# A fused adapter-and-recurrence kernel: batch 0's activations transposed on TensorE, loads and prologue slots in another order

## The chip, the cores and the metric

The kernel runs on one core of a Trainium2 chip. The metric is device time in microseconds of one execution, the median of several runs. Before the change three runs gave 1871.04 to 1874.75 us, median 1872.74.

## The reference

Sixteen batches `x[m]` of 512x512 numbers go through four residual stages. The last one is recurrent: batch `l` is its time step.

```python
x = x + lap(x)            # zX, zY: second differences, zR: x*(1-x), coefficients per batch
x = x + adapter1(x)       # z = relu(x @ Wd + bd); y = x + z @ Wu + bu; LN(y)*g + b
x = x + adapter2(x)       # the same form; each batch picks its weights by an id
h = gelu(x @ W1 + b1)     # 512 -> 2048
phi = LN((LN(h) * g1 + be1) @ W2 + b2)     # 2048 -> 512; the outer LN has g2, be2
s = (1 - a[l]) * s + a[l] * phi[l]         # every fourth step: s = LN(gelu([s, s_two_before] @ Wt + bt))
out[l] = x + s
```

## The kernel before, in words

A batch is four tiles of 128 rows (`j` = 0 to 3, each with 512 columns). TensorE multiplies in fp16 with three products for each block of the contraction: every fp32 operand is held as a high half (a cast by ScalarE) and a low half (the rest, one scalar_tensor_tensor of VectorE, line 769 through the helper `stt`). Weights are scaled by 256 and split once, at the start: W1 in four pieces (`w1s`, events W1), W2 in four (`w2s`, events LH for the high and LO for the low halves), the pair of weights of each adapter for each batch (`wraw` to `ws`, events CW; the biases in `ubs`, events UA and UB).

A matmul needs its activations with the contracted dimension on the partitions, so they have to be transposed. `T t m j` does it for tile `j` of batch `m`: `t` = 0 in front of adapter 1, 1 in front of adapter 2 (both into `ft`), 2 in front of W1 (into `x3t`), 3 and 4 for the mix. ScalarE casts into `hl`, VectorE writes the low half beside it, and SP issues one DMA transpose (line 429) that lands in `ft` or `x3t`. Hidden tiles are transposed by DMA as well (line 436, `late<-late`).

The main loop is 256 slots, 16 for a batch. In slot `q` TensorE does up block `q` (12 matmuls of 128x512 against a quarter of W1, line 1019, and one for the bias, line 1021) and down block `q` - 2 (12 matmuls against W2, line 1033). Up block `q` waits for the low half of hidden tile `q` - 2; the first four down blocks wait for the pieces of W2, LO 0 to LO 3. The front of the next batch is done in the same slots: laps, both adapters, transposes. Nine slots ahead of slot 0 (-9 to -1) prepare weights and bring batch 0 through its front.

Every engine walks the table `SLOT` in order and issues its part of each event; nothing is moved at run time, so an instruction that waits holds up all that stands behind it on its engine. The events that matter here:

- LP and L0: a lap of one tile, the first stage. For batch 0 VectorE does it alone but for one pass of ScalarE (`first_lap`, line 932); later POOL does four passes (line 509, `x`, `lh`, `lh`, `la`) and VectorE the last two.
- XG: POOL adds the LN bias (`xr<-x,vec`, `xr<-xr,late`).
- D and U: the two matmuls of an adapter (lines 1000, and 1070 with 1072). Behind U comes what the text calls a normalisation chain: on VectorE `y<-fp,xr`, batch_norm_stats, aggregate, `y<-y,tiny,vec`; two small steps of POOL for the root (`tiny<-tiny`); on VectorE `xr<-y,tiny,xr`.
- CS, CA, CB, CM: a sum over W2 with the weights be1 and g1 of the inner LN. These come as `brow`, which TensorE transposes first (BG, line 1041).
- CE, CG and CP: W2 is scaled by g1 and its mean is taken off, chunk by chunk: chunks 0 to 7 by VectorE (CE, the centring), chunks 8 to 15 scaled by ScalarE (CG) and brought to mean zero by POOL (CP, the subtraction, `wts<-wts,rows`).
- LX: SP loads x for the next batch (line 369); LV, LU, LR: bias and weights of an adapter.

Batch 0's front before slot 0 is laid out by the table `FRONT` (line 73) and `place_first` (line 81). PSUM banks of `fp` go round in threes (`BANK`, line 169).

Of the kernel before, what the change touches and what calls it, by code (L numbers as in the profile page):

```python
# [5 lines left out]
ALU = mybir.AluOpType  # L6
# [66 lines left out]
FRONT = (  # L73
    dict(l=-8, t0=-7, d0=-6, u0=-5, t1=-4, d1=-3, u1=-2, t2=-1),
    dict(l=-7, t0=-5, d0=-4, u0=-3, t1=-2, d1=-1, u1=0, t2=1),
    dict(l=-5, t0=-3, d0=-2, u0=-1, t1=0, d1=1, u1=2, t2=3),
    dict(l=-3, t0=-1, d0=0, u0=1, t1=2, d1=3, u1=4, t2=5),
)


def place_first():
    for j, f in enumerate(FRONT):
        SLOT[f["l"] - 1].append(("LP", 0, j))
        SLOT[f["l"]].append(("L0", 0, j))
        SLOT[f["t0"]].extend([("T", 0, 0, j), ("XG", 0, 0, j)])
        SLOT[f["t1"]].append(("T", 1, 0, j))
        SLOT[f["t1"] + 1].append(("XG", 1, 0, j))
        SLOT[f["t2"]].append(("T", 2, 0, j))
        SLOT[f["u0"]].append(("U", 0, 0, j))
        SLOT[f["u1"]].append(("U", 1, 0, j))  # L90
    for j, f in enumerate(FRONT):
        SLOT[f["d0"]].append(("D", 0, 0, j))
        SLOT[f["d1"]].append(("D", 1, 0, j))


def place_lap(m):
# [35 lines left out]
for _c, _events in {-2: [("CS", 14), ("CS", 15)], -1: [("CB",)]}.items():  # L132
    SLOT[_c].extend(_events)
place_first()
# [8 lines left out]
for _c, _events in {  # L143
    -8: [("CW", 0), ("W2L", 1)], -7: [("W1", 0), ("UA", 0), ("W2L", 2)],
    -6: [("UB", 0), ("W1", 1), ("LR", 1), ("W1L", 3), ("W2L", 3), ("BG",)],
    -5: [("CW", 1), ("LU", 1)] + [("CS", c) for c in range(4)],
    -4: [("UA", 1), ("W1", 2), ("B1",)] + [("CS", c) for c in range(4, 9)],
    -3: [("UB", 1), ("LV", 1), ("LR", 2)] + [("CS", c) for c in range(9, 14)],
    -2: [("W1", 3), ("CA",)],
    -1: [("CM",)] + [("CG", c) for c in range(8, 12)] + [("CE", c) for c in range(4)] + [("CP", c) for c in range(8, 12)] + [("LH", 0)],  # L150
    0: [("LO", 0)] + [("CG", c) for c in range(12, 16)] + [("CE", c) for c in range(4, 8)] + [("CP", c) for c in range(12, 16)] + [("LH", 1)],
    1: [("LO", 1), ("LH", 2)], 2: [("LO", 2), ("LH", 3), ("SI",)], 3: [("LO", 3)],
    5: [("SB",)],
    9: [("WTL", 0)], 11: [("WT", 0)], 12: [("WTL", 1)], 15: [("WT", 1)], 16: [("B2L",)], 18: [("B2",)],
}.items():
    SLOT[_c].extend(_events)
# [11 lines left out]
BANK_USE = find(("D", "U"))  # L168
BANK = {e: i % 3 for i, e in enumerate(BANK_USE)}
# [17 lines left out]
def build(nc, x, zx, zy, zr, id1, id2, alpha, dn_w1, dn_b1, up_w1, up_b1, ln_g1, ln_b1,  # L187
# [6 lines left out]
    with ExitStack() as ctx:  # L194
# [41 lines left out]
        ident = sb("ident", [32, 32])[:, :]  # L236
# [52 lines left out]
        raw_ld, vec_ld, ubr_ld = sem("raw_ld"), sem("vec_ld"), sem("ubr_ld")  # L289
# [69 lines left out]
        def _(sp):  # L359
# [42 lines left out]
            def turn(t, m, j):  # L402
# [3 lines left out]
                if t < 2:  # L406
                    dst = ft_of(t, m)[:, :, :, j * P:(j + 1) * P]
                    if (t, m) == (0, 1):
                        sp.wait_ge(s_wsl, 2)
                    elif (t, m) == (1, 1):  # L410
                        sp.wait_ge(dn_done, down_of(1, 0, j))
                    elif (t, m) != (0, 0):
                        sp.wait_ge(dn_done, down_of(0, m, j) if t else down_of(1, m - 1, j))
                elif t == 2:
                    dst = x3t[:, :, :, j * P:(j + 1) * P]
                    if m == 0:
                        sp.wait_ge(s_w1l, NT)
                    else:
                        sp.wait_ge(w1_done, 16 * (m - 1) + FB * (j + 1))
# [19 lines left out]
            def event(e):  # L439
# [13 lines left out]
                if e[0] == "SI":  # L453
                    sp.wait_ge(s_wsl, 1)
                    sp.dma_start(s, rows_of(s_init)).then_inc(s_sld, 16)
# [33 lines left out]
            sp.dma_start(b1_raw, spread(b1).to_broadcast([2, F])).then_inc(s_b1ld, 16)  # L489
            for n, t in enumerate((b2, g2, be2, gt)):  # L490
                sp.dma_start(rows[:, n], spread(t).to_broadcast([P, D])).then_inc(s_rows, 16)
# [15 lines left out]
        def _(pool):  # L507
# [9 lines left out]
            def event(e):  # L517
# [65 lines left out]
            def lap(m, r):  # L583
# [3 lines left out]
                pool.wait_ge(tlo_done, TURN[0, m - 1, r] + 1)  # L587
# [10 lines left out]
            for row in (ones, b1r):  # L598
# [10 lines left out]
                               pattern=[[-1, 32]], channel_multiplier=1).then_inc(s_cst, 1)  # L609
# [17 lines left out]
        def _(act):  # L627
# [20 lines left out]
            def event(e):  # L648
                if e[0] == "W2L":
                    load_w2(e[1])  # L650
                if e[0] == "W1":
# [6 lines left out]
                if e[0] == "B1":  # L658
                    act.wait_ge(s_b1ld, 16)
                    act.wait_ge(s_cst, 11)  # L660
                    copy(b1r[0:2], b1_raw, s_b1m, scale=wsm[0:2])
                if e[0] == "BG":
                    act.wait_ge(s_bgt, 1)
                    copy(bg1.rearrange("p c v -> p v c"), fp[:, 3, 0:32].rearrange("p (v c) -> p v c", v=2), s_bg1)
# [87 lines left out]
            for k in range(NT - 1):  # L752
                act.dma_start(w1_raw[k], w1[k * P:(k + 1) * P, :]).then_inc(s_w1ld[k], 16)
            load_w2(0)
# [12 lines left out]
        def _(dve):  # L767
# [67 lines left out]
            def event(e):  # L835
# [146 lines left out]
        def _(pe):  # L982

            def take(e):

                i = BANK_USE.index(e)
                if i >= 3:
                    last = BANK_USE[i - 3]
                    if last[0] == "D":
                        pe.wait_ge(zlo_done, DOWN[last[1:]] + 1)  # L990
                    else:
                        pe.wait_ge(yf_done, UP[last[1:]] + 1)
# [13 lines left out]
            def up_block(q):  # L1006
# [3 lines left out]
                if fc == 0:  # L1010
                    wait_turn(pe, 2, l, j)
                if q == 0:
                    pe.wait_ge(s_w1l, NT)
                    pe.wait_ge(s_b1, 1)
# [23 lines left out]
            def event(e):  # L1038
                if e[0] == "BG":
                    pe.wait_ge(s_brow, 32)  # L1040
                    pe.transpose(fp[:, 3, 0:32], brow[:, :], ident).then_inc(s_bgt, 1)
# [9 lines left out]
                if e[0] == "CB":  # L1051
                    pe.wait_ge(s_cs, 1)
                    for n, bank in enumerate((phi[:, 1], fp[:, 3])):
                        mm = pe.matmul(bank, ident[0:2, n:n + 1].to_broadcast([2, P]), sums, start=True, stop=True)
                    mm.then_inc(s_csum, 1)
                if e[0] == "D":
                    _, y_, m, j = e
                    w, cols, src = 2 * m + y_, tile_cols(j), ft_of(y_, m)
                    for i in range(NT) if j is None else (j,):
                        wait_turn(pe, y_, m, i)  # L1060
# [65 lines left out]
```

## Time and profile before

| | |
|---|---|
| median of three runs | 1872.74 us |
| profiled execution, its own time | 1874.01 us |
| span in the profile | 1872.0 us |
| TensorE busy | 1716.3 us, 92% |
| VectorE busy | 1358.9 us, 73% |
| ScalarE, POOL busy | 788.8 us, 835.1 us |

The profile numbers lines by the kernel before. PE is TensorE, PEld its weight loads, DVE VectorE, ACT ScalarE, POOL GpSimd, SPq the DMA issues of SyncE. An entry of the timeline may merge several instructions of one kind (x4), and its length then goes from the first to the last. In the names `late` is a work area that holds many tiles at different times, `wts` holds two pieces of W2 at the start.

### The profile page before, as it was taken

The numbers are of one execution on the slowest core, as the hardware profiler recorded it, in microseconds if no ns is written. First come the engines' busy times: TensorE is split into PE (matmuls) and PEld (weight loads), VectorE is DVE, ScalarE is ACT, GpSimd is POOL, SyncE is SP. The second block draws the span as 40 slices with busy tenths as digits, with TensorE's granted clock in tenths as the row PEclk, the third lists the DMA queues.
The fourth block names the chain that finished last, engine by engine and source line by source line (L and its number), as shares of the span: only waits on it lengthen the run. The fifth ranks groups of instructions, "written<-read, shape, count | busy, mean of one in ns | idle before, by whom it ended". The sixth has DMA issues, their size and how long they took to land.

```text
span 1872.0 us, 25553 instructions
## 1 busy us (share of the span) xinstructions
PE 1716.3 (92%) x7805; PEld 759.7 (41%) x7805; DVE 1358.9 (73%) x2036; ACT 788.8 (42%) x1780; POOL 835.1 (45%) x1068
## 2 busy tenths in 40 slices
PE   1658879999999999999999999999999999999997
PEld 0223334443444444444444444444444444444443
DVE  4787668788676877868676786868678686867433
ACT  2354434444434344444344434445444444444332
POOL 2274345444444644445444454545444453543212
PEclk9879989999999999999999999999999999999999
DMA  8335655655546465565646455565645556555422
GB/s 282 85 64 129 140 124 111 138 113 111 123 89 137 106 129 108 106 132 113 141 97 139 86 103 129 113 147 119 134 92 99 119 110 141 108 108 101 85 55 52
DMA packets 563988, 216.22 MB, mean 116 GB/s; under 512 B 516328, under 2 KB 532744, under 8 KB 561162
## 3 DMA queue, kind: packets, MB, share of 16 engines
q1 hardware_dynamic: 560732, 207.23, 52.3%
q10 hardware_dynamic: 3120, 7.37, 1.1%
q8 instruction: 62, 1.02, 0.2%
q14 instruction: 74, 0.61, 0.1%
HBM read 71.91 MB, written 16.78 MB: 47 GB/s over the span
## 4 chain that ended last, share of the span: by engine, by line
PE 37%; DVE 25%; issue 13%; POOL 13%; DMA 7%; ACT 4%; SPq 1%; DVEq 0%; POOLq 0%; ACTq 0%
PE hp L1019 14%; PE phi L1033 13%; POOL tiny L509 5%; DMA late<-late 5%; DVE late L769 5%; PE fp L1090 4%; DVE tiny L804 4%; DVE y L769 3%; DVE xr L769 3%; POOL lh L509 3%; DVE hl L769 2%; PE fp L1000 2%; POOL x L509 2%; POOL la L509 2%; ACT hl L629 2%
## 5 line engine op out<-in xcount | busy, mean ns | idle before, releaser
L1033 PE MATMUL phi<-w2s,late 128*128 128x512 f16 x3072 | 713.5, 382 | 38.3 <-DMA late<-late 37.8
L1019 PE MATMUL hp<-w1s,x3t 128*128 128x512 f16 x3072 | 709.9, 381 | 24.2 <-DVE late L769 22.3
L509 POOL TENSOR_TENSOR tiny<-tiny 128x1 f32<-128x1 f32 x544 | 272.6, 501 | 879.5 <-DVE tiny L773 626.1
L1033 PEld LDWEIGHTS phi<-w2s,late 128*128 128x128 f16 x3072 | 299.3, 99 | 417.6 <-DMA late<-late 58.8
L1019 PEld LDWEIGHTS hp<-w1s,x3t 128*128 128x128 f16 x3072 | 298.8, 98 | 398.3 <-DVE late L769 35.0
L637 ACT ACTIVATE hp<-hp 128x512 f32<-128x512 f32 x256 | 148.9, 582 | 423.4 <-PE hp L1021 422.8
L629 ACT ACTIVATE hl<-xr 128x512 f16<-128x512 f32 x128 | 80.5, 629 | 360.2 <-DVE xr L769 360.2
L769 DVE SCALAR_TENSOR_TENSOR late<-hp,late 128x512 f16<-128x512 f32 x256 | 174.5, 682 | 69.3 <-ACT late L643 69.1
L769 DVE SCALAR_TENSOR_TENSOR xr<-y,tiny,xr 128x512 f32<-128x512 f32 x128 | 172.3, 1346 | 71.1 <-POOL tiny L509 71.1
L629 ACT ACTIVATE late<-hp 128x512 f16<-128x512 f32 x256 | 153.0, 598 | 57.4 <-DMA late<-late 50.2
L643 ACT ACTIVATE late<-hp 128x512 f16<-128x512 f32 x256 | 151.4, 591 | 0.0
L769 DVE SCALAR_TENSOR_TENSOR y<-fp,xr 128x512 f32<-128x512 f32 x128 | 87.7, 685 | 63.1 <-PE fp L1072 62.8
L769 DVE SCALAR_TENSOR_TENSOR la<-x,coef,la 128x512 f32<-128x512 f32 x64 | 65.7, 1027 | 79.1 <-POOL la L509 79.0
L769 DVE SCALAR_TENSOR_TENSOR hl<-xr,hl 128x512 f16<-128x512 f32 x128 | 106.2, 830 | 16.2 <-ACT hl L629 8.8
L1000 PE MATMUL fp<-ft,ws 128*128 128x512 f16 (+1 forms) x396 | 84.0, 363 | 35.8 <-DMA ft<-hl 35.8
L509 POOL TENSOR_TENSOR xr<-x,vec 128x512 f32<-128x512 f32 x64 | 97.3, 1522 | 40.0 <-DMA vec<-in_L_cond_ln_b 22.6
L509 POOL TENSOR_TENSOR lh<-xin 128x510 f32<-128x510 f32 x120 | 114.6, 973 | 0.0
L509 POOL TENSOR_TENSOR xr<-xr,late 128x512 f32<-128x512 f32 x52 | 67.9, 1306 | 103.2 <-DVE late L769 85.7
L1072 PE MATMUL fp<-ws,zs 128*128 128x512 f16 x372 | 103.2, 387 | 0.0
L769 DVE SCALAR_TENSOR_TENSOR y<-y,tiny,vec 128x512 f32<-128x512 f32 x124 | 96.8, 780 | 4.4
L1021 PE MATMUL hp<-b1r,ones 128*128 128x512 f16 x256 | 97.0, 379 | 0.0
L769 DVE SCALAR_TENSOR_TENSOR zs<-fp,zs 128x512 f16<-128x512 f32 (+1 forms) x38 | 22.8, 600 | 98.9 <-ACT zs L629 98.9
(122 smaller groups left out, 1709.2 us busy)
## 6 DMA issues: line engine op xcount, KB each, us to landing
xin<-in_x SPq DMA_DIRECT2D x16, 1024.0 KB
out<-xr SPq DMA_DIRECT2D x48, 256.0 KB, 3.0
wraw<-in_L_cond_W SPq DMA_DIRECT2D x32, 256.0 KB, 2.8
xin<-in_x SPq DMA_DIRECT2D x32, 252.0 KB
wraw<-in_L_cond_down_w SPq DMA_DIRECT2D x16, 256.0 KB, 2.7
wraw<-in_L_cond_up_w SPq DMA_DIRECT2D x16, 256.0 KB, 3.4
vec<-in_L_cond_ln_g SPq DMA_DIRECT2D x16, 256.0 KB, 3.9
vec<-in_L_cond_ln_b SPq DMA_DIRECT2D x16, 256.0 KB, 4.7
```

Of the source, the lines that this page charges most:

```text
L509: pool.tensor_tensor(out_, a, b, op).then_inc(done, 1)
L629: act.activation(out_, in_, ACT.Copy, scale=scale).then_inc(done, 1)
L637: act.activation(h, h, ACT.Gelu, scale=1.0 / WS, accum_out=hst[:, n % 2, 0, fc:fc + 1])\
L643: act.activation(hs[:, b, 1], h, ACT.Square, accum_out=hst[:, n % 2, 1, fc:fc + 1]).then_inc(sq_done, 1)
L769: dve.scalar_tensor_tensor(out_, a, sc, b, op0, op1).then_inc(done, 1)
L804: dve.bn_stats(bn, y[:, :]).then_inc(bnf_done, 1)
L1000: last = pe.matmul(out_, lhs(u, a), rhs(v, b), start=(q == 0 and t == 0), stop=(q == n - 1 and t == 2))
L1019: pe.matmul(h, x3t[:, u, k, j * P:(j + 1) * P], w1s[:, v, k, cols], start=(k == 0 and u == 0 and v == 0), stop=False)
L1021: pe.matmul(h, ones[:, 0], b1r[:, cols], start=False, stop=True).then_inc(w1_done, 1)
L1033: last = pe.matmul(phi[:, n % 2], ht[:, q % 4, u, k], w2s[:, v, NT * fc + k], start=(fc == 0 and k == 0 and t == 0), stop=(fc == FB - 1 an ...
L1072: last = pe.matmul(bank, zs[:, u, j * P:(j + 1) * P], ws_of(w)[:, v, 1], start=False, stop=(u == 1))
L1090: last = pe.matmul(fp[:, 3], left, wts[:, v, NT * h + k], start=False, stop=(h == 0 and k == NT - 1 and t == 2))
```

## The change

Batch 0 no longer uses T. A new event `X t j` takes its place: TensorE transposes the fp32 tile in four blocks of 128x128 against an identity into one bank of `fp`; ScalarE casts the bank into the high half of `ft` or `x3t`, VectorE writes the low half. Twelve DMA transposes and the passes through `hl` for batch 0 go. XG and later laps wait for the transpose on TensorE where they waited for the low half.

Loads: the ids go ahead of x; W1's first three pieces and W2's first are asked for in slot -8, behind ScalarE's first lap; adapter 2's LN vectors at once; the four row vectors from slot -4; x for batch 1 in slot 0 (before: slot -2). W2's first two pieces change places. b1 comes in two halves.

The table of slots -9 to 6 is written out event by event. With it the last lap of batch 0 moves behind X 2 0, batch 1's laps and the first transposes of batch 1 start one slot later. Banks go round in fours where X or batch 0 use them.

```diff
-FIRST = {1: (1, 2, 3, 4), 2: (-3, -2, 0, 1)}
+FIRST = {1: (2, 3, 4, 5), 2: (-3, -2, 0, 1)}
...
-    b += 2 * (m == 1)
+    b += 3 * (m == 1)
...
     at(8, ("LV", 2 * m + 1), ("LU", 2 * m + 1), ("CW", 2 * m + 1))
+    b = 16 * (m - 1) + 2 * (m == 1)
...
-    for r, c in enumerate((15, 16, 17, 18) if m == 1 else (7, 8, 14, 15)):
+    for r, c in enumerate((16, 17, 18, 19) if m == 1 else (7, 8, 14, 15)):
...
+for _c, _events in {
+    -9: [("LP", 0, 0)],
+    -8: [("WL", 0), ("WL", 1), ("WL", 2), ("W2L", 0)],
+    -7: [("L0", 0, 0), ("CW", 0), ("LP", 0, 1), ("UA", 0), ("W2L", 1)],
...
+    1: [("XG", 0, 0, 3), ("X", 1, 2), ("CB",), ("CM",), ("D", 1, 0, 2), ("LH", 0)] + chunks("CE", 0, 4)
+       + chunks("CG", 8, 12) + chunks("CP", 8, 12),
...
+    6: [("X", 2, 3)],
+}.items():
...
+for _i, _e in enumerate(find(("D", "U", "X"))):
+    BANK[_e] = _i % (4 if _e[0] == "X" or _e[2] == 0 else 3)
...
-            load_x(0)
             for n, t in enumerate((id1, id2)):
                 sp.dma_start(ids[:, n], spread(t)).then_inc(s_ids, 16)
+            load_x(0)
...
+                if e[0] == "X":
+                    t, j = e[1:]
+                    act.wait_ge(tr_done, CROSS[t, j] + 1)
...
+                    copy(cross_dst(t, j, 0), cross_bank(t, j), xhi_done)
...
+                if e[0] == "X":
+                    t, j = e[1:]
+                    dve.wait_ge(xhi_done, CROSS[t, j] + 1)
+                    stt(cross_dst(t, j, 1), cross_bank(t, j), 1.0, cross_dst(t, j, 0), ALU.mult, ALU.subtract, xlo_done)
...
+                    for k in range(NT):
+                        last = pe.transpose(bank[:, k * P:(k + 1) * P], turn_src(t, 0, j)[:, k * P:(k + 1) * P], ident)
+                    last.then_inc(tr_done, 1)
```

TensorE, from the start of the program, before (`fp<-ident,brow` is BG, 1000 is D, 1070 and 1072 are U, 1048 is CS):

```order
L1000 MATMUL fp<-ft,ws 128x128 x12
L1041 MATMUL fp<-ident,brow 128x32
L1070 MATMUL fp<-ubs,ones 128x512
L1072 MATMUL fp<-ws,zs 128x512 x3
L1048 MATMUL phi<-late,bg 2x512 x4
L1000 MATMUL fp<-ft,ws 128x128 x12
```

and now (1079 is X, 1026 D, 1112 and 1114 U):

```order
L1070 MATMUL hp<-ident,brow 128x32
L1079 MATMUL fp<-ident,x 128x128 x4
L1026 MATMUL fp<-ft,ws 128x128 x12
L1079 MATMUL fp<-ident,x 128x128 x4
L1112 MATMUL fp<-ubs,ones 128x512
L1114 MATMUL fp<-ws,zs 128x512 x3
L1026 MATMUL fp<-ft,ws 128x128 x12
L1079 MATMUL fp<-ident,xr 128x128 x4
```

The transpose of brow has moved ahead of everything, and the transposes of tiles 0 and 1 stand between it and the adapter's matmuls.

ScalarE around the preparation of W2, before (`wts<-wts,bg` is CG, the scaling; `w2s<-late` is LH; `la<-xin` is LP; `hp,tiny<-hp` is the gelu of a hidden tile):

```order
L747 ACTIVATE la<-xin,coef 128x512
L629 ACTIVATE wts<-wts,bg 128x512 x4
L629 ACTIVATE w2s<-late 128x2048
L629 ACTIVATE hl<-xr 128x512
L637 ACT_TABLE_LOAD
L637 ACTIVATE hp,tiny<-hp 128x512
```

and now (`x3t<-fp` and `ft<-fp` are the casts of X; 725 and the `zs` cast behind it are D):

```order
L644 ACTIVATE x3t<-fp 128x4x128
L773 ACTIVATE la<-xin,coef 128x512
L652 ACTIVATE hp,tiny<-hp 128x512
L644 ACTIVATE late<-hp 128x512
L658 ACTIVATE late,tiny<-hp 128x512
L644 ACTIVATE ft<-fp 128x4x128
L725 ACTIVATE fp<-fp,tiny 128x128
L644 ACTIVATE zs<-fp 128x128
L644 ACTIVATE w2s<-late 128x2048
L644 ACTIVATE wts<-wts,bg 128x512 x4
L773 ACTIVATE la<-xin,coef 128x512
```

The cast of W2's first piece now stands ahead of the scaling of chunks 8 to 11, and the first lap of batch 1 ahead of the second gelu.

POOL, from the additions of batch 0 to the first subtraction, now (`xr<-x,vec` and `xr<-xr,late` are XG, `tiny<-tiny` the small steps of a normalisation chain):

```order
L519 TENSOR_TENSOR tiny<-tiny 128x1 x2
L519 TENSOR_TENSOR xr<-x,vec 128x512
L519 TENSOR_TENSOR tiny<-tiny 128x1 x2
L519 TENSOR_TENSOR xr<-xr,late 128x512
L519 TENSOR_TENSOR xr<-x,vec 128x512
L519 TENSOR_TENSOR tiny<-tiny 128x1 x2
L519 TENSOR_TENSOR xr<-xr,late 128x512
L519 TENSOR_TENSOR tiny<-tiny 128x1 x4
L519 TENSOR_TENSOR x<-xin 128x512
```

Behind the small steps of each of the first three chains an addition now follows at once; before, the first two additions stood ahead of the first chain.

## Rows read from the trace of the kernel before

**Rows 1.** Busy us by stretch: PE, PEld, DVE, ACT, POOL; clock, DMA, GB/s.

```profile
12.80:172.40 159.60, 87.17 (x361) 35.51 (x362) 118.97 (x150) 64.51 (x110) 64.12 (x60) 0.86 0.54 140
...
12.80:84.40 71.60, 30.66 (x101) 9.82 (x102) 46.05 (x61) 21.32 (x29) 13.07 (x12) 0.89 0.61 188
...
272.30:1872.00 1599.70, 1546.06 (x7097) 689.24 (x7095) 1171.14 (x1784) 681.94 (x1583) 720.42 (x934) 1.00 0.53 112
```

**Rows 2.** Timeline of TensorE: start, length, engine, line, operation, what it waited for.

```profile
87.81 2.76 PE L1019 MATMUL hp<-w1s,x3t 128*128 128x512 f16 x12 [1.70 <-DMA x3t<-hl]
...
166.22 2.75 PE L1019 MATMUL hp<-w1s,x3t 128*128 128x512 f16 x12
...
172.48 2.75 PE L1019 MATMUL hp<-w1s,x3t 128*128 128x512 f16 x12
```

**Rows 3.** Chain of waits in order of time: start, length, what.

```profile
4.27 6.26 DMA ids<-in_itok_B
...
24.33 11.34 DMA ft<-hl
...
51.31 15.15 issue
```

**Rows 4.** DMA issues by line: sizes, and us from issue to landing.

```profile
ft<-hl SPq DMA_TRANSPOSE x124, 3.1
...
brow<-in_L_cond_g SPq DMA_DIRECT2D x1, 8.0 KB, 7.3
```

**Rows 5.** Timeline of all engines, 0 to 75 us.

```profile
12.85 0.69 DVE L936 TENSOR_TENSOR x<-xin 128x512 f32<-128x512 f32 x1
...
15.63 0.75 DVE L769 SCALAR_TENSOR_TENSOR x<-lh,coef,la 128x512 f32<-128x512 f32 x1
...
22.00 1.06 ACT L629 ACTIVATE ws<-wraw 128x1024 f16<-128x1024 f32 x1 [8.01 <-DMA wraw<-in_L_cond_up_w]
...
35.75 1.44 PE L1000 MATMUL fp<-ft,ws 128*128 128x128 f16 x12 [35.75 <-DMA ft<-hl]
...
37.12 0.31 PE L1041 MATMUL fp<-ident,brow 32*128 32x32 f32 x1
...
46.17 0.68 DVE L769 SCALAR_TENSOR_TENSOR y<-fp,xr 128x512 f32<-128x512 f32 x1
...
49.12 0.75 DVE L769 SCALAR_TENSOR_TENSOR xr<-y,tiny,xr 128x512 f32<-128x512 f32 x1 [0.51 <-POOL tiny L509]
...
58.82 0.67 DVE L769 SCALAR_TENSOR_TENSOR hl<-x,hl 128x512 f16<-128x512 f32 x1
```

**Rows 6.** Timeline of all engines, 75 to 142 us.

```profile
79.24 0.33 PEld L1054 LDWEIGHTS fp<-late,ident 2*128 2x128 f32 x1 [0.52 <-issue]
...
79.86 1.14 POOL L509 TENSOR_TENSOR tiny<-tiny 128x1 f32<-128x1 f32 x2 [10.09 <-DVE tiny L773]
...
80.98 1.26 POOL L509 TENSOR_TENSOR xr<-xr,late 128x512 f32<-128x512 f32 x1
...
81.11 1.68 DVE L769 SCALAR_TENSOR_TENSOR xr<-y,tiny,xr 128x512 f32<-128x512 f32 x1 [0.51 <-POOL tiny L509]
...
86.30 2.74 DVE L769 SCALAR_TENSOR_TENSOR late<-late,bg,rows 128x512 f32<-128x512 f32 x4
...
87.41 2.55 ACT L629 ACTIVATE wts<-wts,bg 128x512 f32<-128x512 f32 x4
...
89.86 1.90 ACT L629 ACTIVATE w2s<-late 128x2048 f16<-128x2048 f32 x1
...
96.32 7.89 POOL L509 TENSOR_TENSOR wts<-wts,rows 128x512 f32<-128x512 f32 x4
...
111.48 0.68 DVE L769 SCALAR_TENSOR_TENSOR late<-hp,late 128x512 f16<-128x512 f32 x1
...
136.36 1.26 POOL L509 TENSOR_TENSOR x<-xin 128x512 f32<-128x512 f32 x1
...
139.62 1.71 POOL L509 TENSOR_TENSOR la<-la,xin 128x512 f32<-128x512 f32 x1
```

More of the change, by code:

```diff
@@ L142 @@
     place_mix(_n)
[L143 to L156, printed above, removed]
+for _c, _event in {9: ("WTL", 0), 11: ("WT", 0), 12: ("WTL", 1), 15: ("WT", 1), 16: ("B2L",), 18: ("B2",)}.items():
+    SLOT[_c].append(_event)
 def find(kinds):
@@ L167 @@
 SHIFT = {e[1:]: i for i, e in enumerate(find(("XG",)))}
-BANK_USE = find(("D", "U"))
-BANK = {e: i % 3 for i, e in enumerate(BANK_USE)}
+CROSS = {e[1:]: i for i, e in enumerate(find("X"))}
+BANK, LAST_IN = {}, {}
+_users = {}
+for _i, _e in enumerate(find(("D", "U", "X"))):
+    BANK[_e] = _i % (4 if _e[0] == "X" or _e[2] == 0 else 3)
+    LAST_IN[_e] = _users.get(BANK[_e])
+    _users[BANK[_e]] = _e
 def down_of(y, m, j):
@@ L317, in wait_turn, with wait_vec, cross_dst, cross_bank @@
                 eng.wait_ge(xt_ld[(i - 1) % 2], 16 * ((i - 1) // 2 + 1))
+        def wait_vec(eng, w):
+            if w == 1:
+                eng.wait_ge(vec1_ld, 32)
+            else:
+                eng.wait_ge(vec_ld, max(w, 1) * 32)
+        def cross_dst(t, j, u):
+            return (ft if t < 2 else x3t)[:, u, :, j * P:(j + 1) * P]
+        def cross_bank(t, j):
+            return fp[:, BANK["X", t, j]].rearrange("p (k q) -> p k q", k=NT)
         def rows_of(ap):
@@ L415, in turn @@
                     dst = x3t[:, :, :, j * P:(j + 1) * P]
[L416 to L419, printed above, removed]
+                    sp.wait_ge(w1_done, 16 * (m - 1) + FB * (j + 1))
                 elif t == 3:
@@ L445, in event @@
                     load_up(e[1])
+                if e[0] == "RW":
+                    for n, t in enumerate((b2, g2, be2, gt)):
+                        sp.dma_start(rows[:, n], spread(t).to_broadcast([P, D])).then_inc(s_rows, 16)
                 if e[0] == "W1L":
@@ L488, in _ @@
                 sp.dma_start(brow[16 * n:16 * n + 16], t.rearrange("(c p) -> c p", p=P)).then_inc(s_brow, 16)
-            sp.dma_start(b1_raw, spread(b1).to_broadcast([2, F])).then_inc(s_b1ld, 16)
-            for n, t in enumerate((b2, g2, be2, gt)):
-                sp.dma_start(rows[:, n], spread(t).to_broadcast([P, D])).then_inc(s_rows, 16)
+            for n in range(2):
+                sp.dma_start(b1_raw[n], spread(b1[n * F // 2:(n + 1) * F // 2]).to_broadcast([2, F // 2]))\
+                    .then_inc(s_b1ld, 16)
+            load_vec(1)
             for g in sorted(SLOT):
@@ L528, in event @@
                         free_xr(m, j)
+                    elif m == 0:
+                        pool.wait_ge(tr_done, CROSS[1, j] + 1)
                     else:
@@ L586, in lap @@
                     pool.wait_ge(xin_ld, (m + 1) * 112)
-                pool.wait_ge(tlo_done, TURN[0, m - 1, r] + 1)
+                if m == 1:
+                    pool.wait_ge(tr_done, CROSS[0, r] + 1)
+                else:
+                    pool.wait_ge(tlo_done, TURN[0, m - 1, r] + 1)
                 pool.wait_ge(xg_done, SHIFT[0, m - 1, r] + 1)
@@ L658, in event @@
                 if e[0] == "B1":
-                    act.wait_ge(s_b1ld, 16)
+                    act.wait_ge(s_b1ld, 32)
                     act.wait_ge(s_cst, 11)
-                    copy(b1r[0:2], b1_raw, s_b1m, scale=wsm[0:2])
+                    for n in range(2):
+                        copy(b1r[0:2, n * F // 2:(n + 1) * F // 2], b1_raw[n], s_b1m, scale=wsm[0:2])
                 if e[0] == "BG":
                     act.wait_ge(s_bgt, 1)
-                    copy(bg1.rearrange("p c v -> p v c"), fp[:, 3, 0:32].rearrange("p (v c) -> p v c", v=2), s_bg1)
+                    copy(bg1.rearrange("p c v -> p v c"), hp[:, 0, 0:32].rearrange("p (v c) -> p v c", v=2), s_bg1)
                 if e[0] == "CG":
@@ L984, in take @@
             def take(e):
[L986 to L992, printed above, removed]
+                last = LAST_IN[e]
+                if last is not None:
+                    count, of = {"D": (zlo_done, DOWN), "U": (yf_done, UP), "X": (xlo_done, CROSS)}[last[0]]
+                    pe.wait_ge(count, of[last[1:]] + 1)
                 return fp[:, BANK[e]]
@@ L1010, in up_block @@
                 if fc == 0:
-                    wait_turn(pe, 2, l, j)
+                    if l == 0:
+                        pe.wait_ge(xlo_done, CROSS[2, j] + 1)
+                    else:
+                        wait_turn(pe, 2, l, j)
                 if q == 0:
                     pe.wait_ge(s_w1l, NT)
-                    pe.wait_ge(s_b1, 1)
+                    pe.wait_ge(s_b1, 2)
                 wait(pe, lo_done, q - 1)
@@ L1040, in event @@
                     pe.wait_ge(s_brow, 32)
-                    pe.transpose(fp[:, 3, 0:32], brow[:, :], ident).then_inc(s_bgt, 1)
+                    pe.transpose(hp[:, 0, 0:32], brow[:, :], ident[0:32, 0:32]).then_inc(s_bgt, 1)
+                if e[0] == "X":
+                    t, j = e[1:]
+                    if t == 0:
+                        pe.wait_ge(l0x, j + 1)
+                    else:
+                        pe.wait_ge(xn_done, UP[t - 1, 0, j] + 1)
+                    bank = take(e)
+                    for k in range(NT):
+                        last = pe.transpose(bank[:, k * P:(k + 1) * P], turn_src(t, 0, j)[:, k * P:(k + 1) * P], ident)
+                    last.then_inc(tr_done, 1)
                 if e[0] == "CS":
@@ L1058, in event @@
                     w, cols, src = 2 * m + y_, tile_cols(j), ft_of(y_, m)
-                    for i in range(NT) if j is None else (j,):
-                        wait_turn(pe, y_, m, i)
+                    if m == 0:
+                        pe.wait_ge(xlo_done, CROSS[y_, j] + 1)
+                    else:
+                        for i in range(NT):
+                            wait_turn(pe, y_, m, i)
                     pe.wait_ge(wc_lo, w + 1)
```

85 lines of the change are left out of this document (42 added, 43 removed), and 3 rows, old and new, of the table c.

## The prediction

> **What bounds the kernel now.** I read the busy times by stretch first [rows 1]. From 272 us to the end TensorE works 1546.06 of 1599.7 us at a granted clock of 1.00, so there the time is the length of TensorE's own list: a lead that the change has won by then is kept to the end, one for one, and nothing is won behind it. From 12.8 to 172.4 us TensorE works 87.17 of 159.6 us, VectorE 118.97. This start-up is where the kernel can gain, and VectorE has most of its work. Where the start-up ends stands in TensorE's timeline, the second view [rows 2]: the first matmul of slot 0 stands at 87.81, slot 7 starts at 166.22, slot 8 at 172.48. I measure the change by these starts; a slot that TensorE alone sets takes 172.48 - 166.22 = 6.26.
>
> Why VectorE, with 46.05 us of work ahead of slot 0, needs 71.6 for it (the window 12.8 to 84.4) is told by the third, the chain of waits [rows 3]: one DMA transpose, 24.33 to 35.67, holds up the first matmul; a stretch of 15.15 us behind 51.31 belongs to the next transposes and what waits for them. A transpose lands 3.1 us after its issue in the median [rows 4]; the first one, among the loads, took 11.34. So 25.6 us of VectorE's time ahead of slot 0 are waits, and DMA is at the end of most of them.
>
> **The change, part by part.**
>
> *Transposes.* Twelve DMA transposes go (three for each of batch 0's four tiles); twelve X events come. ScalarE's cast and VectorE's low-half pass stay, now reading PSUM. A low-half pass takes 0.67 from SBUF (58.82) [rows 5] and 0.68 from PSUM (111.48) [rows 6], so these edits cost nothing. The Trainium skill (VectorE: DVE Perf Modes, the section on the TRN2 errata) gives a PSUM source a fixed part of 120 cycles against 58 for an SBUF source; an estimate from that page is 0.065 us more for each of twelve passes, 0.8 us in all. The two rows show 0.01, and I go by them; with the page's figure the sum below would end 0.8 us later.
>
> New on TensorE are 48 fp32 transposes of 128x128, which this trace does not show. Nearest rows: the transpose of 32 rows takes 0.31 for 32 columns (37.12) [rows 5]; a load of 128 fp32 columns takes 0.33 (79.24) [rows 6]; an f16 matmul of 128 columns 1.44/12 = 0.12 (35.75) [rows 5]. From below: 0.12 each, 0.5 for an X. From above: 0.33 + 4 x 0.31 = 1.57 each, 6.3 for an X, if the 0.31 grew with the columns. I take 0.37 each, 1.5 for an X, since 0.31 for so few columns must be mostly fixed. TensorE has 72 idle us up to slot 8 to put them in; they count only where VectorE stands waiting for the result.
>
> *Loads.* The ids go ahead of x, and three loads of W1 and the first of W2 wait until ScalarE's first lap. Before, SP waited 6.26 us for the ids behind x [rows 3], and ScalarE stood 8.01 us for the weights that they pick, until 22.00 [rows 5]; asked for some 6 us sooner, these now come before they are wanted. VectorE's first lap began at 12.85. It should not be later now, with less beside its loads; nor is it before 10, since a load takes 7.3 us here (brow) [rows 4] and the coefficients are computed behind it. I take 11. Against this, the transpose of brow is now the first thing on TensorE, ahead of X(0,0). Asked for 6 us sooner, near 10.5, brow comes near 18, and VectorE, free at 16.5 behind a lap and two conversions, waits some 3 us. The load of x for batch 1 is now asked for in slot 0, behind the last lap of batch 0; 10 us later it is there, near 76, ahead of the subtraction below that POOL must do behind it.
>
> *To slot 0.* VectorE does the same work ahead of slot 0, except that one of batch 0's four laps comes behind it: 12.85 to 16.38, 3.53 us [rows 5]. A normalisation chain took 46.17 to 49.87, 3.70 us, where POOL had nothing behind its two small steps; where POOL went straight on to the next addition (80.98), VectorE's last pass took 1.68 in place of 0.75 [rows 6]. The new order puts such an addition behind two chains more: +1.86. Work: 46.05 - 3.53 + 1.86 = 44.4. Waits: 3 for brow, 1 each where ScalarE converts adapter 2's weights and the last of W1 just ahead of VectorE, 2 for hand-overs: 7, between 3 and 15 (more than half of today's 25.6). So slot 0 starts at 11 + 44.4 + 7 = 62.4, **25.4 us sooner**.
>
> *From slot 0 to the W2 chunks.* Here lead is given back. VectorE then has the lap (3.53), a chain (3.70), X(2,1) with 1.5 on TensorE and two passes of 0.68 (2.86), a short copy (0.68), a chain beside POOL (3.70 + 0.93), X(1,2) (2.86), two short passes (1.36) and the centring of four chunks (2.74): 62.4 + 22.4 = 84.8. Behind it ScalarE now does the cast LH(0), 1.90, before it scales chunks 8 to 11, 2.55/4 = 0.64 for the first; before, the scaling came first [rows 6]. POOL's subtraction can start at 87.3 in place of 96.32: **9.0 sooner**.
>
> *POOL's row.* From there POOL has, in order: subtraction 7.89, a lap of batch 1 (136.36 to 141.33) 4.97, an addition 1.26, two small steps 1.14, subtraction 7.89, lap 4.97, small steps 1.14, lap 4.97 [rows 6]. That is 34.2, and twice it must wait for VectorE's lap and the first half of a chain, 3.5 each: 41.2, where the kernel before took 141.33 - 96.32 = 45.0. POOL's last lap ends at 128.5, **12.8 sooner**. The low halves of W2, which the down blocks wait for, and the last tile's transposes for slot 6 come behind this lap.
>
> *To slot 8.* Before, 172.48 - 141.33 = 31.2 us lay between. The lap stands one slot later now, so one slot of 6.26 less lies between, but X(2,3) in slot 6 adds 1.5: 26.4. Slot 8 starts at 154.9, **17.6 sooner**.
>
> *Behind slot 8* the instructions are the old ones, and the stalls there stay. Only adapter 2's last transpose for batch 1 stands one slot nearer to the matmul that reads it: 3.1 us to land leaves TensorE to wait 0 to 3; I take 1. Sum: 17.6 - 1 = 16.6. The profiled execution took 1874.0 us, 1.3 above the median of the three runs; 1874.0 - 16.6 = **1857**.
>
> **The rivals.** *VectorE stays nearly full.* The waits of the written-out order may be fewer than I find. If VectorE works 95% of the time from 11 us until its 118.97 us ahead of slot 8 are done, slot 8 starts at 11 + 125 = 136: 36 sooner, 1838. For it: every X takes the place of a wait, and the table gives each engine its place event by event. Against: over the same work it now reaches 118.97/159.6 = 75% [rows 1], and POOL's row stays beside it.
>
> *The lead is given back.* The W2 preparation may start no sooner than 96.32: then POOL's row and slot 8 stand about 5 us ahead at best, 1869. It decides when the stretch from slot 0 to the chunks grows by 9, say by x of batch 1 landing 20 us after its request, since ScalarE's lap stands ahead of the second gelu in its queue.
>
> *Dear transposes: slower.* If an fp32 transpose costs 1.0 us and not 0.37, each X costs 4.0. Twelve times 2.5 more on VectorE's path is 30 us; the lead of 16.6 turns into 13 us of loss: 1887. The point is 16.6/12 + 1.5 = 2.9 for an X, 0.72 for one. For it: 0.31 for 32 columns times four is 1.24. Against: 0.12 for 128 f16 columns, and half the X lie beside other VectorE work.
>
> That the change does not do what it says is excluded: the order shows the twelve X and no transposes of batch 0 on the queue.
>
> **How the numbers follow.** Forecast 0.62 (1846 to 1867, from the bounds on waits and the start); VectorE nearly full 0.16 (1830 to 1846); given back 0.13 (1867 to 1875); dear transposes 0.07; anything else 0.02, slower. The range 1836 to 1869 holds the forecast, two thirds of the second and a good part of the third, about 8 in 10. What a measurement can tell from no change is 0.2%, 3.7 us: faster is below 1869.0. That is 0.62 + 0.16 + 0.08 = 0.86 for faster; 0.05 of the third is within; 0.09 is slower.
>
> **What would show it.** Right: slot 0 near 62, POOL's first subtraction near 87, its last lap of batch 1 ending near 128, slot 8 near 155, an X at 1 to 2 us on TensorE, and the same 1546 busy us in the last 1600. Wrong: VectorE's lead at slot 0 under 15, transposes over 0.7 each, or a new wait of TensorE behind slot 8 that takes the lead.

## The result, and the profile after

Twenty runs of the changed kernel have a median of 1867.95 us, twenty of the kernel before 1872.55; the ratio is 0.9972, 95% interval [0.9965, 0.9979]. One slow run of each, 2068.44 and 6435.83 us, is left out of the ratio. So the kernel is faster, clear of the noise but by 0.3% only: about 5 us where 16.6 were forecast. The profiled execution took 1865.19 us (span 1863.4), 2.8 under its median; the one of before lay 1.5 above its own (1872.55), so the two profiles stand some 4 us further apart than the medians.

The windows of the changed kernel, in the columns of [rows 1]:

```profile
12.80:172.40 159.60, 113.73 (x482) 50.46 (x483) 126.81 (x159) 70.44 (x123) 73.48 (x70) 0.89 0.46 131
172.40:272.30 99.90, 74.54 (x303) 31.14 (x302) 62.33 (x96) 37.61 (x79) 34.68 (x45) 0.86 0.54 121
...
272.30:1863.40 1591.10, 1541.25 (x7070) 687.28 (x7068) 1166.15 (x1778) 680.50 (x1577) 721.93 (x934) 1.00 0.53 112
```

Up to 172.4 us TensorE and VectorE both did more than before. In the next 100 us both did less than in the kernel before, which had 83.07 and 67.84 us of work there: what was won was lost in this stretch. Behind it the time is TensorE's list, as before: from slot 20 (266.50) to the end TensorE works 1547.05 of 1596.90 us. TensorE's timeline says where the lead went, with slots 0, 8, 12, 13 and 20 and the matmul D(1,1) of adapter 2 for batch 1 (line 1026), which stands in slot 12:

```profile
64.52 2.76 PE L1048 MATMUL hp<-w1s,x3t 128*128 128x512 f16 x12
...
155.45 2.75 PE L1048 MATMUL hp<-w1s,x3t 128*128 128x512 f16 x12
...
185.98 2.75 PE L1048 MATMUL hp<-w1s,x3t 128*128 128x512 f16 x12 [0.38 <-DVE late L792]
201.09 5.28 PE L1026 MATMUL fp<-ft,ws 128*128 128x512 f16 x12 [12.14 <-DVE ws L792]
...
209.00 2.75 PE L1048 MATMUL hp<-w1s,x3t 128*128 128x512 f16 x12
...
266.50 2.75 PE L1048 MATMUL hp<-w1s,x3t 128*128 128x512 f16 x12
```

And the kernel before, from the same view, slots 12, 13 and 20:

```profile
201.87 2.75 PE L1019 MATMUL hp<-w1s,x3t 128*128 128x512 f16 x12
204.68 2.75 PE L1000 MATMUL fp<-ft,ws 128*128 128x512 f16 x12
...
209.89 2.76 PE L1019 MATMUL hp<-w1s,x3t 128*128 128x512 f16 x12
...
272.31 2.75 PE L1019 MATMUL hp<-w1s,x3t 128*128 128x512 f16 x12
```

The lead is 87.81 - 64.52 = 23.3 us at slot 0, 172.48 - 155.45 = 17.0 at slot 8 [rows 2], 15.9 at slot 12 and 0.9 at slot 13. Of the 15.0 lost there, 12.14 are TensorE standing idle for `ws`, the low half of adapter 2's weights; D(1,1) then took 5.28 in place of 2.75, at a granted clock of 0.50, the lower level, behind those idle 12 us: 12.14 + 2.53 = 14.7. By slot 20 the lead is 5.8 again: slot 14 alone is 4.7 shorter than before. There TensorE had stood 3.17 us for a hidden tile, issued by SP at 214.60 right behind the loads of the next weights (213.05 to 214.50); now these loads end at 203.98, and no hidden tile is issued until 209.05. That is read from SP's rows; no run was made to test it. The hidden tile took 8.5 us to land there and 4.9 in the changed kernel. In both10 (below) one is again issued right behind the loads and takes 8.9, yet slot 14 lasts 6.36: what a late tile costs also hangs on when TensorE wants it.

What made `ws` late is told by the chain of waits of the changed kernel (start, length, what):

```profile
187.19 1.29 SPq L435
...
189.80 0.35 SPq L397
...
191.42 0.30 SPq L407
...
192.25 1.99 DMA tiny<-in_L_cond_b
...
194.89 1.90 ACT wts L644
...
199.02 0.68 DVE late L792
199.71 1.14 DVE ws L792
200.85 0.24 issue
201.09 5.28 PE fp L1026 x12
```

SP issues the last transpose, adapter 2's LN vectors (LV), then its biases (LU). ScalarE stands until the last bias lands (`tiny`), since its next instruction is UA(3); behind that stands its cast of the first half of Wt, the mix's weights (event WT 0); VectorE waits for that cast to write the low half of Wt, and only behind this pass come hidden tile 11 (`late`) and the low half `ws`. The timeline of ScalarE and VectorE shows what this queue cost:

```profile
187.60 1.06 ACT L644 ACTIVATE ws<-wraw 128x1024 f16<-128x1024 f32 x1
...
194.26 0.72 ACT L644 ACTIVATE ubs<-ubr,tiny 4x512 f16<-4x512 f32 x1 [5.61 <-DMA tiny<-in_L_cond_b]
...
196.81 2.29 DVE L792 SCALAR_TENSOR_TENSOR wts<-late,wts 128x2048 f16<-128x2048 f32 x1 [9.53 <-ACT wts L644]
...
199.62 1.22 DVE L792 SCALAR_TENSOR_TENSOR ws<-wraw,ws 128x1024 f16<-128x1024 f32 x1
```

The high half of `ws` was ready at 188.66, and VectorE then stood idle 9.53 us for Wt; the low half began at 199.62. The Trainium skill (PSUM — Partial Sum Buffer, the section on engine and sequencer instructions) calls the queues of ScalarE and VectorE strict FIFO; the trace agrees, with 11 us between the two. In the kernel before the same pass stood ahead of Wt:

```profile
198.53 1.23 DVE L769 SCALAR_TENSOR_TENSOR ws<-wraw,ws 128x1024 f16<-128x1024 f32 x1
...
204.38 0.72 ACT L629 ACTIVATE ubs<-ubr,tiny 4x512 f16<-4x512 f32 x1 [3.00 <-DMA tiny<-in_L_cond_b]
...
206.94 2.29 DVE L769 SCALAR_TENSOR_TENSOR wts<-late,wts 128x2048 f16<-128x2048 f32 x1 [6.52 <-ACT wts L629]
```

VectorE stood 6.52 us for Wt there too, but nothing that TensorE wanted next was behind it. In the diff this is one line that shows no change: `at(8, LV, LU, CW)` for adapter 2 now stands under `b += 3` (slot 11 for batch 1, before 10), while UA, UB and D(1,1), behind the new line that sets `b` again, stay in slots 11 and 12. So the loads and the conversion of adapter 2's weights moved one slot nearer to what needs them, and in VectorE's order past Wt, which did not move.

### The profile page after: what moved, and what is told of

It reads as the page before. It is cut to its first block, busy times and chain, and to the rows that moved or that the text cites. A ratio compares the mean times of both kernels' runs of the same rounds, so it can differ in the third digit from the quotient of the medians.

```text
span 1863.4 us, 25631 instructions
## 1 busy us (share of the span) xinstructions
PE 1729.5 (93%) x7853; PEld 768.9 (41%) x7853; DVE 1356.1 (73%) x2037; ACT 790.1 (42%) x1781; POOL 835.2 (45%) x1068
## 4 chain that ended last, share of the span: by engine, by line
PE 37%; DVE 26%; issue 12%; POOL 12%; DMA 5%; ACT 5%; SPq 1%; DVEq 0%; ACTq 0%; POOLq 0%
PE hp L1048 14%; PE phi L1062 13%; POOL tiny L519 5%; DVE late L792 5%; DMA late<-late 4%; PE fp L1132 4%; DVE tiny L827 3%; DVE y L792 3%; DVE xr L792 3%; POOL lh L519 2%; PE fp L1026 2%; DVE hl L792 2%; POOL x L519 2%; POOL la L519 2%; ACT hl L644 2%
## 5 line engine op out<-in xcount | busy, mean ns | idle before, releaser
L644 ACT ACTIVATE hl<-xr 128x512 f16<-128x512 f32 x120 | 75.5, 629 | 312.9 <-DVE xr L792 312.9
L792 DVE SCALAR_TENSOR_TENSOR hl<-xr,hl 128x512 f16<-128x512 f32 x120 | 98.8, 823 | 14.1 <-ACT hl L644 7.0
```

The source lines that it names most:

```text
L644: act.activation(out_, in_, ACT.Copy, scale=scale).then_inc(done, 1)
L792: dve.scalar_tensor_tensor(out_, a, sc, b, op0, op1).then_inc(done, 1)
```

## The experiments

**Whose order?** Theory A: the conversion CW(3) behind Wt. Theory B: the vectors' load LU(3) one slot later. Theory C: the last transpose, the step that I had priced. Theory D: VectorE has too much to do here, and the lead would go anyway. Four kernels, on one chip. Each replaces the same line, the first three in the changed kernel, before_late in the kernel before (only cw10 shows the line that goes):

```diff
 cw10:        -    at(8, ("LV", 2 * m + 1), ("LU", 2 * m + 1), ("CW", 2 * m + 1))
              +    at(8, ("LV", 2 * m + 1), ("LU", 2 * m + 1)); at(8 - (m == 1), ("CW", 2 * m + 1))
 lu10:        +    at(8, ("LV", 2 * m + 1), ("CW", 2 * m + 1)); at(8 - (m == 1), ("LU", 2 * m + 1))
 both10:      +    at(8, ("LV", 2 * m + 1)); at(8 - (m == 1), ("LU", 2 * m + 1), ("CW", 2 * m + 1))
 before_late: +    at(8 + (m == 1), ("LV", 2 * m + 1), ("LU", 2 * m + 1), ("CW", 2 * m + 1))
```

cw10: 

> Only adapter 2's weight conversion CW(3) moves back, from slot 11 to slot 10. Theory A (VectorE's order: the low half of these weights stands behind the low half of Wt, which stands 9.5 us for ScalarE): D(1,1) starts near 190 and not at 201; the pass over hidden chunk 11 still stands behind Wt until 199, so slot 13 starts near 200 in place of 209.0, and the time falls by 5 to 9 us against the changed kernel, to 1857 to 1861. Theory B (all of it hangs on ScalarE's wait for adapter 2's vectors, loaded one slot later): D(1,1) is freed, but slot 13 stays beyond 205 and under 3 us are won. Theory C (the prediction's own step, the last transpose lands too close to D(1,1)): D(1,1) stays at 200 or later, no change. Theory D (VectorE has too much to do here, the lead goes anyway): slot 13 is sooner, but slot 20 is not, and the time is within 2 us of the changed kernel.

lu10: 

> Only the load of adapter 2's vectors LU(3) moves back, from slot 11 to slot 10, ahead of LV(3) on SP. Theory B: ScalarE no longer stands 5.6 us for the last of these vectors, the cast of Wt, VectorE's pass over Wt, hidden chunk 11 and the weights' low half all come 5.6 sooner, D(1,1) starts near 195.5 and slot 13 near 203.4; the time falls by 4 to 6 us, to 1860 to 1862. Theory A says the same of the start of D(1,1), but that some 5 us of idle TensorE stay until the order is mended too. Theory C: no change of D(1,1). Theory D: slot 13 sooner, time within 2 us.

both10: 

> CW(3) and LU(3) both move back to slot 10. Theories A and B together: D(1,1) starts near 190, when the last transpose has landed, hidden chunk 11 is free near 194, and slot 13 starts near 196 to 197: 12 to 13 us sooner than in the changed kernel, of which as much is kept at the end as no later stall takes: 1853 to 1858. Theory C: D(1,1) at 200, no change. Theory D: slot 13 near 197 but slot 20 within 2 us of 266.5, and the time within 2 us of the changed kernel.

before_late: 

> The kernel before, with LV(3), LU(3) and CW(3) one slot later (slot 11 in place of 10), the rest untouched: the part that I blame, added alone. Theories A and B: D(1,1), which started at 204.68, now waits for VectorE's low half behind Wt, near 215, with slot 13 some 10 us later than 209.89; later slots have slack of a few us to win back, so 4 to 10 us slower than before. Theory C (the transposes) and D: within 2 us of the kernel before.

| | us, median | ratio to before, interval | slot 12 | D(1,1) | slot 13 | slot 12 to 13 |
|---|---|---|---|---|---|---|
| before | 1872.64 | | 201.87 | 204.68 | 209.89 | 8.0 |
| after | 1867.95 | 0.9972 [0.9965, 0.9979] | 185.98 | 201.09 | 209.00 | 23.0 |
| cw10 | 1861.42 | 0.9942 [0.9928, 0.9956] | 189.17 | 193.97 | 202.81 | 13.6 |
| lu10 | 1862.84 | 0.9955 [0.9937, 0.9973] | 188.54 | 197.91 | 204.93 | 16.4 |
| both10 | 1855.61 | 0.9916 [0.9901, 0.9930] | 185.65 | 190.53 | 195.71 | 10.1 |
| before_late | 1881.56 | 1.0050 [1.0035, 1.0066] | 202.47 | 213.45 | 220.30 | 17.8 |

(The median of after is from its own session, the slots are from one profile each.) cw10 and lu10 came out some 3 us later at slot 12 than the changed kernel, from the start-up, so I read them by the last column. Each repair gives back a part, 9.4 and 6.6 us, and both 13.0: A and B each name one link of the same chain. LV stays late in all three. The times of cw10 and lu10 lie 0.4 and 0.8 us above the ranges that I had given. TensorE's timeline, cw10 first:

```profile
193.97 2.75 PE L1026 MATMUL fp<-ft,ws 128*128 128x512 f16 x12 [1.83 <-DMA ft<-hl]
202.81 4.24 PE L1048 MATMUL hp<-w1s,x3t 128*128 128x512 f16 x12 [3.50 <-DVE late L792]
```

D(1,1) is free, but hidden tile 11 still stands behind Wt on VectorE, and slot 13 waits for it. In lu10 D(1,1) still waits for the weights, 6.41 us:

```profile
197.91 4.60 PE L1026 MATMUL fp<-ft,ws 128*128 128x512 f16 x12 [6.41 <-DVE ws L792]
204.93 2.75 PE L1048 MATMUL hp<-w1s,x3t 128*128 128x512 f16 x12
```

In both10 the conversion runs at 186.21, on VectorE, and D(1,1) waits for the last transpose alone:

```profile
185.65 2.75 PE L1048 MATMUL hp<-w1s,x3t 128*128 128x512 f16 x12 [0.39 <-DVE late L792]
190.53 2.75 PE L1026 MATMUL fp<-ft,ws 128*128 128x512 f16 x12 [1.92 <-DMA ft<-hl]
195.71 2.75 PE L1048 MATMUL hp<-w1s,x3t 128*128 128x512 f16 x12
...
255.07 2.75 PE L1048 MATMUL hp<-w1s,x3t 128*128 128x512 f16 x12
```

C is worth 1.92 us here, no more, and that is what keeps slot 12 to 13 at 10.1 where the kernel before had 8.0. D falls: the lead is 14.2 at slot 13 and 17.2 at slot 20, and the time is 17.0 under before. The converse holds too: before_late adds to the kernel before only the later slot of LV, LU and CW, and D(1,1) stands there as well:

```profile
213.45 4.43 PE L1000 MATMUL fp<-ft,ws 128*128 128x512 f16 x12 [8.01 <-DVE ws L769]
220.30 2.75 PE L1019 MATMUL hp<-w1s,x3t 128*128 128x512 f16 x12
```

That kernel is 8.9 us slower than before.

**The terms that held.** Three more kernels test the start-up, two of them on the repaired kernel, both10. xtwice does each X's transposes twice, xfirst asks for x ahead of the ids again, before_ids makes only this one edit the other way round in the kernel before:

```diff
 xtwice:     -                    for k in range(NT):
             +                    for k in [*range(NT)] * 2:
 xfirst:     +            load_x(0)
                          for n, t in enumerate((id1, id2)):
                              sp.dma_start(ids[:, n], spread(t)).then_inc(s_ids, 16)
             -            load_x(0)
 before_ids: -            load_x(0)
                          for n, t in enumerate((id1, id2)):
                              sp.dma_start(ids[:, n], spread(t)).then_inc(s_ids, 16)
             +            load_x(0)
```

xtwice: 

> The repaired kernel (both10) with each X's four transposes done twice into the same bank, so each X holds TensorE 1.1 us longer at the lower clock level and 0.65 at the higher: the price of the transposes, doubled. The prediction's view (they count only where VectorE stands waiting, which is about half of them): 3 to 7 us slower than both10. The rival of dear transposes, as its sum was made, has all twelve on the path: 8 to 13 us slower. If they are hidden: under 2 us.

xfirst: 

> The repaired kernel (both10) with x asked for ahead of the ids again, as in the kernel before: one part of the change undone. The prediction's view (the ids 6 us sooner take away ScalarE's wait for the weights that they pick): slot 0 comes 3 to 8 us later, 1859 to 1864. Rival: VectorE's start hangs on the coefficients alone, and a wait for the weights is hidden behind the laps: within 2 us of both10.

before_ids: 

> The kernel before with one edit: the ids are asked for ahead of x (the three loads of W1 and the first of W2 stay where they are, and so do the DMA transposes). Converse of xfirst, which lost 8 us by slot 0. If the order of the two requests alone is worth that, slot 0 comes 6 to 8 us ahead of 87.81 and the time falls by 4 to 8 us, to some 1866. Rival: the order pays only together with the transposes on TensorE and the later loads of W1, since the first DMA transpose, among the loads, lands late whatever is asked for ahead of it: slot 0 within 2 us of 87.81, and the time within 2 us of the kernel before.

xtwice took 1860.58 us, ratio 0.9920 [0.9905, 0.9935], against 0.9916 and 0.9921 [0.9907, 0.9934] in the two sessions of both10. Doubling the transposes costs nothing that these intervals show. They leave room for some 3 us, so of the 3 to 7 that I expected only the lower end is possible, and the 8 to 13 of the rival are not. The doubled X and the single one, from TensorE's timelines of xtwice and of the changed kernel:

```profile
16.77 1.97 PE L1079 MATMUL fp<-ident,x 128*128 128x128 f32 x8
```

```profile
17.03 1.11 PE L1079 MATMUL fp<-ident,x 128*128 128x128 f32 x4
...
70.96 0.66 PE L1079 MATMUL fp<-ident,xr 128*128 128x128 f32 x4
```

One fp32 transpose takes 0.28 us at first and 0.17 later, as one of four back to back. The Trainium skill (TensorE: Matmul & The Clock Gate, Part 4, on transposes) has some 390 ns for one of bf16 alone and some 275 in a kernel; for fp32 the first ones here come to the second figure and the later ones lie under both, and the measurement decides.

xfirst took 1864.33 us, ratio 0.9940 [0.9925, 0.9955], slot 0 at 72.17 against 64.21 in both10: the request order is worth some 6 to 8 us at slot 0 and, by the ratios, about 4 of the time, though the intervals touch. VectorE's waits from 10 to 70 us in xfirst begin with a wait that both10 does not have:

```profile
DVE ws L792 <- ACT ws L644: 8.2, 1, 8.2
```

But before_ids gains nothing: 1875.16 us, ratio 1.0007 [0.9996, 1.0017], slot 0 at 89.45. The rival was right here. Three rows of its timeline say why:

```profile
16.05 0.69 DVE L936 TENSOR_TENSOR x<-xin 128x512 f32<-128x512 f32 x1 [2.99 <-DMA xin<-in_x]
...
22.98 1.06 ACT L629 ACTIVATE ws<-wraw 128x1024 f16<-128x1024 f32 x1 [5.43 <-DMA wraw<-in_L_cond_up_w]
...
36.89 1.44 PE L1000 MATMUL fp<-ft,ws 128*128 128x128 f16 x12 [36.89 <-DMA ft<-hl]
```

With W1 and W2 asked for at once, x lands 3 us later and the weights no sooner (22.98 against 22.00, [rows 5]), and the first DMA transpose still holds the first matmul. So the order of the requests paid where the big loads are held back and the transposes no longer stand among the loads, and did not pay without either; which of the two it needs, no run separates.

**More from the same table.** The forecast had 3 us of waits for brow. In the changed kernel it was 3.51, but for another reason: ScalarE's cast of the first X stood behind its own request for piece 2 of W2, in the timeline of ScalarE, its queue and VectorE:

```profile
17.14 5.02 ACTq L661 DMA_DIRECT2D wts<-in_L_cond_W  x1
...
22.21 0.60 ACT L644 ACTIVATE ft<-fp 128x512 f16<-128x512 f32 x1 [4.87 <-issue]
...
22.84 0.69 DVE L792 SCALAR_TENSOR_TENSOR ft<-fp,ft 128x512 f16<-128x512 f32 x1 [3.51 <-ACT ft L644]
```

w2l is both10 with that request behind the cast, wt17 is w2l with the conversion of Wt's second half moved as well (both show parts of longer lines):

```diff
 w2l:  -    -6: [("UB", 0), ("BG",), ("W2L", 2)],
       +    -6: [("UB", 0), ("BG",)],
       -         ("W2L", 3)],
       +         ("W2L", 2), ("W2L", 3)],
 wt17: -15: ("WT", 1)
       +17: ("WT", 1)
```

w2l: 

> The repaired kernel (both10) with one more edit: piece 2 of W2 is asked for behind ScalarE's cast of X(0,0) and not ahead of it. In the changed kernel ScalarE's queue stood 5.02 us in that request and VectorE 3.51 us behind it. If that wait is on the path to slot 0 as the prediction's sum has it (waits ahead of slot 0 count one for one), slot 0 comes 3 to 4 us sooner, and so does all behind it: 1851 to 1853. Rival: the request is only late by as much elsewhere (piece 3 or the cast of W1 stands instead), or a later landing of W2 holds up the column sums: no change, 1855 to 1857.

wt17: 

> The kernel w2l with the conversion of the second half of Wt moved from slot 15 to slot 17. VectorE's pass of 2.29 us stands there ahead of the normalisation and the hidden pass for which TensorE waits 5.8 us before slot 17 (in the kernel before too). If VectorE's order sets that wait, it shrinks by 2 to 3 us and TensorE keeps its higher clock level sooner: 2 to 5 us under w2l. Rival: the pass only meets the next slots' passes, no change.

In the first profile of w2l slot 0 comes 1.7 us sooner than in both10 and slot 2 at the same 82.25. TensorE's timeline names what ate it, the four small fp32 matmuls of CB, both10 first:

```profile
78.49 2.57 PE L1093 MATMUL phi<-late,ident 2*128 2x512 f32 x4
```

```profile
77.28 3.78 PE L1093 MATMUL phi<-late,ident 2*128 2x512 f32 x4
```

They started 1.21 us sooner and took 1.21 longer: the granted clock from there to 81.1 us was 0.50 in w2l, the lower level, and 0.75 in both10, a mean of both levels. TensorE had worked 4.26 of the 7.2 us ahead of them in w2l, at a clock of 0.88; in both10 5.46 of 8.4, at 1.00. The times of the two came from different chips, so both ran again beside each other.

both10 again: 

> The repaired kernel both10 again, beside w2l and wt17 on one chip, since their first times came from two chips. Slot 20 near 255.1 again. If the time follows slot 20, all three are within 1.5 us of each other.

w2l again: 

> The kernel w2l again. Its slot 20 stood at 255.00 against 255.07 of both10: by that view within 1.5 us of both10_b. If the ratios to the kernel before are right (0.9884 against 0.9916), 4 to 6 us under both10_b, and the gain must lie behind slot 20.

wt17 again: 

> The kernel wt17 again. Slot 20 at 254.65: within 1.5 us of both10_b by that view, 4 to 5 us under it by the ratios of the first runs.

| | first session | ratio | second session | ratio | slot 20, both profiles |
|---|---|---|---|---|---|
| both10 | 1855.61 | 0.9916 [0.9901, 0.9930] | 1857.74 | 0.9921 [0.9907, 0.9934] | 255.07, 258.24 |
| w2l | 1854.12 | 0.9884 [0.9864, 0.9903] | 1852.19 | 0.9901 [0.9885, 0.9918] | 255.00, 251.69 |
| wt17 | 1853.56 | 0.9892 [0.9874, 0.9909] | 1852.33 | 0.9897 [0.9880, 0.9913] | 254.65, 250.19 |

This time CB took 3.78 us in both10 and 2.68 in w2l: which level it meets differs between runs of one kernel. The second profile of both10 is 1.7 us later at slot 0 and 3.3 at slot 2 than its first, that of w2l 1.5 and 3.1 sooner. So slot 0 of w2l leads by 1.7 us in the first pair and by 4.8 in the second. The first pair was one draw, and its reading at slot 2 (nothing gained) does not hold: the ratios of w2l lie 0.002 to 0.003 under those of both10 in both sessions, some 4 to 6 us, though the intervals touch. The wait at the cast, 3.2 and 2.6 us in both10's two profiles, is gone from VectorE's waits in w2l; how much of the rest is the draw stays open. In wt17 the wait ahead of slot 17 fell from 5.79 to 3.59 us, as I had expected, but from slot 8 to slot 20 only some 1 us of that is left (99.22 against 100.34, and 98.75 against 99.74), and the times do not tell wt17 from w2l. Both beat the kernel before by some 20 us and, by the ratios, the changed one by 13 to 17.

The last stretch varies too. From slot 20 to the end the profiles took between 1593.8 us (wt17's second profile) and 1603.7 (before_late), with the same 7097 matmuls on TensorE; w2l's first profile stood at slot 20 with both10's, at 255.0, and ended 5.4 us later. So a lead at slot 20 reaches the end of a single run only to some 5 us, and the times above are medians of several.

## Why the prediction was wrong, step by step

- **The start**: slot 0 was forecast at 62.4 and came at 64.52. VectorE's first lap began at 12.99, not 11, since the coefficients landed no sooner (10.71 against 10.57) and 2.3 us of work on them follow. From the first lap to the last pass ahead of slot 0 VectorE worked 43.28 us (44.4 forecast) and waited some 6 (7 forecast); the wait for brow had the length forecast and the other cause above.
- **The price of the transposes**: forecast 1.5 us for an X, measured 1.11 and 0.66. A VectorE pass from PSUM took 0.69 (22.84), as from SBUF; the rival of dear transposes falls with these rows and with xtwice.
- **POOL's row**: the first subtraction was forecast at 87.3 and came at 87.84, its length 5.38 and not 7.89. The last lap of batch 1 was forecast to end at 128.5 and ended at 126.69, in POOL's timeline:

```profile
87.84 5.38 POOL L519 TENSOR_TENSOR wts<-wts,rows 128x512 f32<-128x512 f32 x4 [6.19 <-ACT wts L644]
...
125.43 1.26 POOL L519 TENSOR_TENSOR la<-la,xin 128x512 f32<-128x512 f32 x1
```

- **Slot 8**: forecast 154.9, measured 155.45; the lead 17.6, measured 17.0. That it came this close is partly luck, since the errors on the way cancel: slot 0 was 2.1 late, the stretch from there to the subtraction 1.6 shorter than forecast, POOL's row 2.4 shorter (38.85 and not 41.2), the stretch from there to slot 8 2.4 longer (28.8 and not 26.4).
- **Behind slot 8**, the step that failed: "the instructions are the old ones, and the stalls there stay. Only adapter 2's last transpose for batch 1 stands one slot nearer to the matmul that reads it". The price of that transpose was right (0 to 3, I took 1; both10 shows 1.92). But it was not the only thing one slot nearer: LV, LU and CW of adapter 2 moved too. CW's low half went past Wt on VectorE, and LU's biases, on which ScalarE's cast of Wt waits, came later; slot 12 lost 15.0 us, of which 13.0 come back with LU and CW and 1.92 are the transpose. I had followed each queue to slot 8 by name and took the rest as old. "The stalls there stay" failed as well, in the other direction: 4.9 us of the loss came back by slot 20, 4.7 of them in slot 14, where the old wait of 3.17 us for a hidden tile is gone.
- **The rivals**: the lead was given back, as the second rival has it in size, 1869, but not where that rival put it: the subtraction started on time. So the time lies inside the stated range of 1836 to 1869 by luck, at the end that was there for this rival. The text names a new wait of TensorE behind slot 8 among what would prove it wrong; it had no price and no chance of its own. With LU and CW moved back the sum holds: 16.6 forecast, 17.0 and 14.3 by the medians of both10.

## What to carry to other kernels

Where engines walk a fixed order, an event that moves by one slot is priced by what it passes on each queue, not by the slot: one line of the table, moved by a slot, cost 15 us, because a pass of 1.22 us came to stand behind a pass that waits for a load, and that load came later as well. When a base index in such a table changes, list every event that hangs on it, those on lines without a mark in the diff above all, and ask of each who reads it first. Put a conversion that TensorE needs soon ahead of anything that waits for a load.

## What the runs showed of the hardware

Doubling 48 fp32 transposes on TensorE, some 0.9 us more for each of the first X, left the time where it was, to within some 3 us. A DMA request on ScalarE's queue held ScalarE itself for 5.02 us at 17.14, with the DMA engines at a busy share of 1.00 (17 to 22 us); the same kind of request took 0.37 at 25.46 with a share as high (1.02 from 23 to 26 us), so what makes it wait is not settled. And the start-up of one and the same kernel moved by 3 us between two runs, 1.2 of it with the clock level that four small matmuls met, and the stretch behind slot 20 took w2l 1602.5 us in one profile and 1597.0 in the other; so one profile settles nothing of that size.
